# First loads in halves on two queues, and two moves in the last batch of a graph-attention kernel

## The chip, the cores and the metric

One NeuronCore of a Trainium2 chip runs the whole kernel. The metric is the time of one execution on the device in microseconds (us). An execution with the hardware profiler also leaves a trace of every instruction and every DMA transfer.

## The reference

For each of 16 graphs the input is x (512 nodes by 512 features, fp32); one adjacency matrix `adj` (512 by 512, zeros and ones) serves as the mask for all of them.

```python
z_l = x @ W_lang.T ;  z_g = x @ W_grav.T ;  v = x @ W_V.T
zn  = z_l / max(norm(z_l), 1e-8)
A_l = max(zn @ zn.T, 0) * not_eye
d2  = max(sq + sq.T - 2 * z_g @ z_g.T, 0)          # sq = row sums of z_g**2
A_g = exp(-d2 / (2 * sigma**2)) * not_eye
K_l = A_l * adj / max(row_sum(A_l * adj), 1e-8)    # K_g likewise from A_g
K   = w_l * K_l + (1 - w_l) * K_g                  # w_l = sigmoid(gate_logit)
out = layernorm(x + (K @ v) @ W_O.T)               # over features, eps 1e-5
```

## The kernel before, in words

Each 512 by 512 matrix is four row tiles of 128 partitions by 512 (T = 4). Every fp32 operand of a product is split into a high part (a copy on ScalarE) and a low part (a subtraction on VectorE), and a product is three TensorE passes: high by high, high by low, low by high (`product_step`, lines 345 to 349). A projection of one row tile is so 12 matmuls of 512 columns, 4 blocks of the contraction by 3 passes. W_V and W_O are multiplied once, at the start, to `wvo`; then u = x wvo and the result is K u.

Every engine has its own list of instructions, in an order written out by hand, and they meet through semaphores. TensorE's results go through a ring of four PSUM banks (`ring`), in an order that the lists `BATCH` and `LAST` (lines 63 to 71) fix; before a tile takes a bank, TensorE waits until the tile four places earlier has been read (`claim_bank`, on the semaphore `evacuated`). Four further banks (`g_bank`) hold the Gram matrices, and, at the start, transposes.

**The start.** TensorE runs `WARM_UP` matmuls on a tile of zeros (lines 388 to 390); each appears as two passes in the trace. Meanwhile SP loads x of the first graph in four column blocks of 256 KB (lines 276 to 278), then W_lang, W_V, W_O, two scalars and the adjacency matrix; ScalarE's queue loads W_grav in four column blocks (lines 606 to 608). In the program W_grav's tile `wg_nat` is the buffer `al`, x's is `y`, and the trace shows those names. A block holds 128 columns of all four row tiles. As soon as a block is in (`x0_loaded[k]`, `wg_loaded[k]`, lines 398 to 401), TensorE transposes its four 128 by 128 pieces (line 342); ScalarE and VectorE split the result (lines 627, 799). TensorE's order is: the first blocks of x and W_grav, the second blocks of both, the products of the first blocks (`start_zg_first`, lines 415 to 427), and so on block by block.

**The last two graphs** (`last_two`) run interleaved, as there is no next graph whose projections could fill TensorE. VectorE's list for them is lines 1110 to 1184. For the very last graph it masks the Gram matrix of z_l and sums its rows (`mask_al`), makes four small scales of 128 by 4 from the sums (`scale_of_al`, lines 936 to 949), and combines each row tile of both kernels into K (`combine`, line 954). TensorE transposes each row tile of K (`transpose_k`, lines 509 to 513, waiting for `k_ready`), and multiplies it by u (`aggregate`). In between VectorE writes the low parts of u's tiles (`lo`, line 773).

After a tile of K u, VectorE adds the residual x (line 985), takes sums for the layer norm (`row_sums`, line 992), makes mean and variance (`statistics`, lines 998 and 1000), GpSimd raises the variance to the power -1/2 (line 1222), and VectorE normalises (`normalise`, line 1004); SP stores the row tile (line 268). The very last row tile is done in two column halves: residual (line 1014), sums (line 1019), shared statistics (lines 1025, 1027), two normalising passes (line 1032), and one store of 128 KB each, from SP and from ScalarE's queue (line 244). The program ends when all stores have landed.

The list of VectorE for this end, before the change:

```python
s.residual_half(1, 0)
s.normalise(1, T - 2)
s.row_sums_half(1, 0)
s.residual_half(1, 1)
s.row_sums_half(1, 1)
s.statistics_of_halves(1)
for h in range(2):
    s.normalise_half(1, h)
```

Of the kernel before, what the change touches and what calls it, by code (L numbers as in the profile page):

```python
# [39 lines left out]
P = 128  # L40
# [3 lines left out]
RING = 4  # L44
Q = 32

WARM_UP = 7

# [51 lines left out]
def graph_attention(nc, x, adj, w_lang, w_grav, w_v, w_o, gate_logit, log_sigma, out):  # L102
    B, N, D = x.shape
    T = N // P
# [5 lines left out]
    x_rows = x.rearrange("b (t p) d -> b p t d", p=P)  # L110
# [5 lines left out]
    def natural(w):  # L116
        return w.rearrange("(t p) d -> p t d", p=P)

    with ExitStack() as ctx:
# [14 lines left out]
        y = sb("y", [P, T, D])  # L134
# [102 lines left out]

        SP_PARTS, ACT_PARTS = (0, 1), (2, 3)

        def store_last_half(engine, h):  # L240

            c = slice(h * (D // 2), (h + 1) * (D // 2))
            engine.wait_ge(half_done, h + 1)
            engine.dma_start(out_rows[B - 1][T - 1][:, c], y_last[:, T - 1, c]).then_inc(stored, 16)
# [12 lines left out]
        @block.sync  # L257
        def _(sp):
            def load_blocks(tile, blocks, loaded):

                for a in range(QN):
                    sp.dma_start(tile[a * Q:(a + 1) * Q, :, :].rearrange("j k (c i) -> j k c i", i=Q),
                                 blocks[a]).then_inc(loaded, 16)

            def store_rows(b, rows=y, row_tiles=range(T)):
                for i in row_tiles:
                    sp.wait_ge(y_done, b * T + (i + 1))
                    sp.dma_start(out_rows[b][i], rows[:, i, :]).then_inc(stored, 16)

            def load_residual(b):  # L270

                sp.wait_ge(stored, b * (16 * T))
                sp.dma_start(y[:, :, :], x_rows[b]).then_inc(y_loaded, 16)


            for k in range(T):
                sp.dma_start(y[:, :, k * P:(k + 1) * P], x_rows[0][:, :, k * P:(k + 1) * P])\
                    .then_inc(x0_loaded[k], 16)
            sp.dma_start(wl_nat[:, :, :], natural(w_lang)).then_inc(wl_loaded, 16)
            sp.dma_start(wv_nat[:, :, :], natural(w_v)).then_inc(wv_loaded, 16)  # L280
            load_blocks(wo_blocks, w_o_blocks, wo_loaded)
            sp.dma_start(gate_in, gate_logit.to_broadcast([P, 1])).then_inc(scalars_loaded, 16)
            sp.dma_start(sig_in, log_sigma.to_broadcast([P, 1])).then_inc(scalars_loaded, 16)
            sp.dma_start(mask[:, :, :], natural(adj)).then_inc(adj_loaded, 16)

            sp.wait_ge(wv_split, T)
            load_blocks(xb, x_blocks[1], xb_loaded)

            def turn_off(which, b, rows_done):

                g = ("g", "l").index(which)
                sp.wait_ge(rows_done, b * T + T)
                sp.dma_start(off_turned[g], off_wide).then_inc(off_stored, 16)
                fetch_off(sp, which, b, SP_PARTS)

            def turn_k(b):

                for i in range(T):
                    sp.wait_ge(k_blocks, b * T + (i + 1))
                    sp.dma_start(k_turned[i], ag[:, i, :]).then_inc(k_stored[i], 16)  # L300
                    if i:
                        fetch_k(sp, b, i - 1, SP_PARTS)
                fetch_k(sp, b, T - 1, SP_PARTS)

            def load_x(b):
                sp.wait_ge(whole_transposed, b * T)
                load_blocks(xb, x_blocks[b], xb_loaded)

            def batch(b, parity, stream):
                turn_off("g", b, gg_off)  # L310
                load_x(b + 2)
                turn_off("l", b, gl_off)
                if b:
                    load_residual(b)
                turn_k(b)
                store_rows(b)

            def last_two(b, stream):

                turn_off("g", b, gg_off)  # L320
                turn_off("l", b, gl_off)
                load_residual(b)
                sp.wait_ge(whole_transposed, b * T + 2 * T)
                sp.dma_start(y_last[:, :, :], x_rows[b + 1]).then_inc(y_last_loaded, 16)
                store_rows(b)
                store_rows(b + 1, y_last, range(T - 1))
                store_last_half(sp, 0)

            all_batches(sp, batch, last_two)
            sp.wait_ge(stored, 16 * (T * B + 1))  # L330

        @block.tensor
        def _(pe):
# [59 lines left out]
            def start_tile(kind, k):  # L393
                n = START.index((kind, k))
                if n >= T:

                    pe.wait_ge(start_evacuated, n - (T - 1))
                if kind == "xT":
                    pe.wait_ge(x0_loaded[k], 16)
                elif kind == "wgT":  # L400
                    pe.wait_ge(wg_loaded[k], 16)
                elif k == 0:
                    pe.wait_ge(wl_loaded, 16)
                src = {"xT": y, "wgT": wg_nat, "wlT": wl_nat}[kind]
                transposed(g_bank[n % T], [src[:, j, k * P:(k + 1) * P] for j in range(T)]).then_inc(start_ready, 1)
# [195 lines left out]
        def _(act):  # L601
# [1 line left out]
            act.wait_ge(neg_half_ready, 1)  # L603
            nc.scalar.activation(gate_1p, neg_half[:, 0:1], ACT.Exp).then_inc(table_loaded, 1)

            for k in range(T):
                act.dma_start(wg_nat[:, :, k * P:(k + 1) * P], natural(w_grav)[:, :, k * P:(k + 1) * P])\
                    .then_inc(wg_loaded[k], 16)

# [159 lines left out]
        def _(dve):  # L769
# [340 lines left out]
            def last_two(b, stream):  # L1110
                s = Steps(b, stream)
                until_scales(s)
                s.lo("zl", 1, 2, zl)
                s.combine(0, 0)
                s.lo("zl", 1, 3, zl)
                s.lo("u", 1, 0, u[1])
                for i in range(1, T):
                    s.combine(0, i)
                s.diagonals(1, gg_rows, 0.5, hsq, gg_diag, range(T - 1))
                s.lo("kT", 0, 0, kT)  # L1120
                s.diagonals(1, gg_rows, 0.5, hsq, gg_diag, [T - 1])
                s.lo("kT", 0, 1, kT)
                s.residual(0, 0)
                s.row_sums(0, 0)
                s.exponents_row(1)
                s.exponent(1, 0)
                s.lo("kT", 0, 2, kT)
                s.exponent(1, 1)
                s.lo("kT", 0, 3, kT)
                s.exponent(1, 2)  # L1130
                s.exponent(1, 3)
                s.statistics(0, 0)
                s.mask_ag(1, 0)
                s.residual(0, 1)
                s.row_sums(0, 1)
                s.mask_ag(1, 1)
                s.normalise(0, 0)
                s.statistics(0, 1)
                s.mask_ag(1, 2)
                s.diagonals(1, gl_rows, 1.0, nsq, gl_diag)  # L1140
                s.clamp_norms(1)
                s.mask_ag(1, 3)
                s.scale_of_ag(1)
                s.normalise(0, 1)
                s.residual(0, 2)
                s.repeat_row("r", 1)
                s.scale_first_mask(1)
                s.mask_al(1, 0)
                s.mask_al(1, 1)
                s.lo("u", 1, 1, u[1])  # L1150
                s.mask_al(1, 2)
                s.mask_al(1, 3)
                s.lo("u", 1, 2, u[1])
                s.scale_of_al(1)
                s.combine(1, 0)
                s.combine(1, 1)
                s.row_sums(0, 2)
                s.lo("u", 1, 3, u[1])
                s.combine(1, 2)
                s.lo("kT", 1, 0, kT)  # L1160
                s.combine(1, 3)
                s.residual(0, 3)
                s.lo("kT", 1, 1, kT)
                s.row_sums(0, 3)
                s.statistics(0, 2)
                s.statistics(0, 3)
                s.normalise(0, 2)
                s.normalise(0, 3)
                for i in range(T - 1):
                    s.residual(1, i)  # L1170
                    s.row_sums(1, i)
                    if i + 2 < T:
                        s.lo("kT", 1, i + 2, kT)
                    s.statistics(1, i)
                    if i:
                        s.normalise(1, i - 1)
                s.residual_half(1, 0)
                s.normalise(1, T - 2)
                s.row_sums_half(1, 0)
                s.residual_half(1, 1)  # L1180
                s.row_sums_half(1, 1)
                s.statistics_of_halves(1)
                for h in range(2):
                    s.normalise_half(1, h)

# [80 lines left out]
```

## Time and profile before

| | us |
|---|---|
| median of 3 runs | 964.87 |
| lowest and highest of the 3 | 963.5, 964.89 |
| the profiled execution, its time | 964.01 |
| the profiled execution, span from the first to the last instruction | 962.2 |

| engine | busy, us | share of the span |
|---|---|---|
| TensorE (matmul) | 954.2 | 99% |
| TensorE (weight load) | 827.1 | 86% |
| VectorE | 699.2 | 73% |
| ScalarE | 323.2 | 34% |
| GpSimd | 146.1 | 15% |

The times are for the whole launch, the span for the instructions alone; the difference of 1.8 us lies around them. In the rows below, PE is TensorE's matmuls, PEld its weight loads, DVE VectorE, ACT ScalarE, POOL GpSimd, SP SyncE; a q behind the name means the engine's queue that issues DMAs. All times in them count from the first instruction. A matmul's end is modelled, so the start of the next instruction says more than the end of the last. Idle time stands in square brackets with what ended it.

### The profile page before, as it was taken

To read this page: it belongs to the slowest core of one execution; us is meant where nothing else is said; L and a number is where in the kernel's file an instruction comes from. 1 tells how busy PE (TensorE), PEld (TensorE's weight loads), DVE (VectorE), ACT (ScalarE), POOL (GpSimd) and SP (SyncE) were. 2 spreads that over 40 slices of the span, in tenths; PEclk is the share of its full clock that TensorE was granted. 3 is DMA by queue.
4 is the path that set the end of the run, shared out by engine and by line. 5 is a ranking of instruction groups with operands and counts; after the bars stand their busy time and mean duration, and the time that the engine had idled before them with its cause. 6 is when DMAs were issued, how large, how long until landed. Compare 5 with 4: busy or idle time off the path is not lost.

```text
span 962.2 us, 13252 instructions
## 1 busy us (share of the span) xinstructions
PE 954.2 (99%) x4806; PEld 827.1 (86%) x4806; DVE 699.2 (73%) x1962; ACT 323.2 (34%) x632; POOL 146.1 (15%) x155
## 2 busy tenths in 40 slices
PE   9999999999999999999999999999999999999997
PEld 8888888988888888888988889888888888889886
DVE  4467868767786776858777686777868778687588
ACT  5343243232432424243232432424233232432341
POOL 2002120021200212111021200212001121200231
PEclk9999999999999999999999999999999999999999
DMA  8322363442534434353442534524354432631301
GB/s 219 88 63 74 106 148 101 113 156 82 125 110 115 148 95 113 112 129 123 121 135 90 137 99 110 164 87 122 100 134 129 119 125 86 152 100 66 121 22 66
DMA packets 217456, 108.35 MB, mean 113 GB/s; under 512 B 140720, under 2 KB 189104, under 8 KB 217392
## 3 DMA queue, kind: packets, MB, share of 16 engines
q1 hardware_dynamic: 190368, 93.09, 34.8%
q10 hardware_dynamic: 27024, 14.43, 5.1%
q8 instruction: 38, 0.62, 0.3%
q14 instruction: 26, 0.21, 0.1%
HBM read 64.23 MB, written 43.25 MB: 112 GB/s over the span
## 4 chain that ended last, share of the span: by engine, by line
PE 98%; DMA 1%; DVE 1%; issue 0%; ACT 0%; POOL 0%; POOLq 0%; ACTq 0%; DVEq 0%
PE ring L347 24%; PE ring L348 24%; PE ring L349 24%; PE g_bank L347 8%; PE g_bank L349 8%; PE g_bank L348 8%; PE g_bank L342 1%; DMA off_turned<-off 0%; PE ring L342 0%; PE ring L500 0%; PE g_bank L390 0%; DMA off<-off_turned 0%; PE g_bank L385 0%; PE ring L421 0%; PE ring L424 0%
## 5 line engine op out<-in xcount | busy, mean ns | idle before, releaser
L773 DVE TENSOR_TENSOR zg_lo<-ring,zg_hi 128x512 fp32r<-128x512 f32 x64 | 43.9, 689 | 104.4 <-ACT zg_hi L613 104.4
L1222 POOL TENSOR_TENSOR rstd<-var_eps,neg_half 128x1 f32<-128x1 f32 x64 | 41.3, 646 | 420.1 <-DVE var_eps L1000 417.9
L347 PE MATMUL ring<-xT_hi,wlT_hi 128*128 128x512 f32 x256 | 101.1, 395 | 0.0
L347 PE MATMUL ring<-xT_hi,wgT_hi 128*128 128x512 f32 x252 | 100.2, 398 | 0.0
L348 PE MATMUL ring<-xT_lo,wlT_hi 128*128 128x512 f32 x256 | 99.7, 389 | 0.0
L349 PE MATMUL ring<-xT_hi,wlT_lo 128*128 128x512 f32 x256 | 99.7, 389 | 0.0
L347 PE MATMUL ring<-wvo_hi,xT_hi 128*128 128x512 f32 x256 | 99.7, 389 | 0.0
L348 PE MATMUL ring<-wvo_lo,xT_hi 128*128 128x512 f32 x256 | 99.6, 389 | 0.0
L349 PE MATMUL ring<-wvo_hi,xT_lo 128*128 128x512 f32 x256 | 99.6, 389 | 0.0
L348 PE MATMUL ring<-xT_lo,wgT_hi 128*128 128x512 f32 x252 | 98.5, 391 | 0.0
L349 PE MATMUL ring<-xT_hi,wgT_lo 128*128 128x512 f32 x252 | 98.3, 390 | 0.0
L1215 POOL TENSOR_TENSOR mask_r<-mask,row 128x512 f32<-128x512 f32 x63 | 80.2, 1306 | 52.3 <-DVE row L868 52.3
L347 PE MATMUL g_bank<-zl_hi 128*128 128x384 f32 (+1 forms) x256 | 79.1, 309 | 0.9 <-DVE ag L877 0.9
L349 PE MATMUL g_bank<-zg_hi,zg_lo 128*128 128x384 f32 (+1 forms) x256 | 79.1, 309 | 0.0
L349 PE MATMUL g_bank<-zl_hi,zl_lo 128*128 128x384 f32 (+1 forms) x256 | 79.1, 309 | 0.0
L347 PE MATMUL g_bank<-zg_hi 128*128 128x384 f32 (+1 forms) x256 | 79.1, 309 | 0.0
L348 PE MATMUL g_bank<-zg_lo,zg_hi 128*128 128x384 f32 (+1 forms) x256 | 79.0, 309 | 0.0
L348 PE MATMUL g_bank<-zl_lo,zl_hi 128*128 128x384 f32 (+1 forms) x256 | 79.0, 309 | 0.0
L1209 POOL TENSOR_TENSOR r<-nsq_max,neg_half 128x4 f32<-128x4 f32 x16 | 16.9, 1057 | 317.8 <-DVE nsq_max L909 317.8
L613 ACT ACTIVATE zl_hi<-ring 128x512 fp32r<-128x512 f32 x64 | 37.8, 592 | 79.5 <-PE ring L349 79.5
L773 DVE TENSOR_TENSOR zl_lo<-ring,zl_hi 128x512 fp32r<-128x512 f32 x64 | 43.4, 680 | 28.4 <-ACT zl_hi L613 28.4
L613 ACT ACTIVATE zg_hi<-ring 128x512 fp32r<-128x512 f32 x64 | 38.3, 598 | 67.5 <-PE ring L349 65.5
(145 smaller groups left out, 2214.8 us busy)
## 6 DMA issues: line engine op xcount, KB each, us to landing
xb<-in_x_dram SPq DMA_DIRECT2D x60, 256.0 KB, 4.7
out_dram<-y SPq DMA_DIRECT2D x60, 256.0 KB, 2.0
k_turned<-ag SPq DMA_DIRECT2D x56, 256.0 KB, 2.5
y<-in_x_dram SPq DMA_DIRECT2D x14, 1024.0 KB, 7.0
off_turned<-off SPq DMA_DIRECT2D x30, 384.0 KB, 2.3
al<-k_turned SPq DMA_DIRECT2D x112, 64.0 KB, 2.2
al<-k_turned ACTq DMA_DIRECT2D x112, 64.0 KB, 2.7
off<-off_turned SPq DMA_DIRECT2D x60, 96.0 KB, 2.4
```

What stands on the lines that cost most here:

```text
L342: last = nc.tensor.transpose(bank[:, j * P:(j + 1) * P], blk, ident[:, :])
L347: nc.tensor.matmul(psum, lh, rh, start=k == 0, stop=False)
L348: nc.tensor.matmul(psum, lh, rl, start=False, stop=False)
L349: return nc.tensor.matmul(psum, ll, rh, start=False, stop=k == T - 1)
L613: nc.scalar.activation(pair[0][:, i, :], bank[:, :], ACT.Copy).then_inc(hi_written, 1)
L773: nc.vector.tensor_tensor(pair[1][:, i, :], bank[:, :], pair[0][:, i, :].bitcast(F32), ALU.subtract).then_inc(evacuated, 1)
L1209: nc.gpsimd.tensor_tensor(r[:, :], nsq_max[:, :], neg_half[:, :], ALU.pow).then_inc(r_ready, 1)
L1215: nc.gpsimd.tensor_tensor(mask_r[:, i, :], mask[:, i, :], row[:, :], ALU.mult)\
L1222: nc.gpsimd.tensor_tensor(rstd[:, i:i + 1], var_eps[:, i:i + 1], neg_half[:, 0:1], ALU.pow)\
```

## The change

There are three edits.

The first blocks of x and W_grav are no longer loaded whole by one queue each. SP loads row tiles 0 and 1 of x's first block and then the same of W_grav's; ScalarE's queue loads row tiles 2 and 3 of both. TensorE waits for two arrivals on each (32 in place of 16). The other three blocks stay as they were, behind these. `WARM_UP` goes from 7 to 6.

In the list of VectorE for the last graph, the low part of u's tile 2 moves behind the scales and the first `combine`.

At the end the normalising pass of row tile 2 moves from between the two half tiles to behind their statistics.

```diff
-WARM_UP = 7
+WARM_UP = 6
...
+        def load_first_block(engine, rows):
+
+            t = slice(rows[0], rows[-1] + 1)
+            engine.dma_start(y[:, t, 0:P], x_rows[0][:, t, 0:P]).then_inc(x0_loaded[0], 16)
+            engine.dma_start(wg_nat[:, t, 0:P], natural(w_grav)[:, t, 0:P]).then_inc(wg_loaded[0], 16)
...
-            for k in range(T):
+            load_first_block(sp, (0, 1))
+            for k in range(1, T):
                 sp.dma_start(y[:, :, k * P:(k + 1) * P], x_rows[0][:, :, k * P:(k + 1) * P])\
                     .then_inc(x0_loaded[k], 16)
...
-                    pe.wait_ge(x0_loaded[k], 16)
+                    pe.wait_ge(x0_loaded[k], 16 if k else 32)
                 elif kind == "wgT":
-                    pe.wait_ge(wg_loaded[k], 16)
+                    pe.wait_ge(wg_loaded[k], 16 if k else 32)
...
-            for k in range(T):
+            load_first_block(act, (2, 3))
+            for k in range(1, T):
                 act.dma_start(wg_nat[:, :, k * P:(k + 1) * P], natural(w_grav)[:, :, k * P:(k + 1) * P])\
                     .then_inc(wg_loaded[k], 16)
...
                 s.mask_al(1, 3)
-                s.lo("u", 1, 2, u[1])
                 s.scale_of_al(1)
                 s.combine(1, 0)
+                s.lo("u", 1, 2, u[1])
                 s.combine(1, 1)
...
                 s.residual_half(1, 0)
-                s.normalise(1, T - 2)
                 s.row_sums_half(1, 0)
                 s.residual_half(1, 1)
                 s.row_sums_half(1, 1)
                 s.statistics_of_halves(1)
+                s.normalise(1, T - 2)
                 for h in range(2):
                     s.normalise_half(1, h)
```

## Rows read from the trace of the kernel before

**Rows 1.** The page, the chain that ended last: shares of the span by engine.

```profile
PE 98%; DMA 1%; DVE 1%; issue 0%; ACT 0%; POOL 0%; POOLq 0%; ACTq 0%; DVEq 0%
```

**Rows 2.** Timeline of the start: start us, us, engine, line, operation, out<-in, xcount.

```profile
0.81 2.09 SPq L277 DMA_DIRECT2D y<-in_x_dram  x4
...
0.94 1.55 ACTq L607 DMA_DIRECT2D al<-in_L_gnn_W_grav_dram  x3
...
1.12 3.35 PE L390 MATMUL g_bank<-zeros 128*128 128x128 f32 x14 [1.12 <-DVE zeros L795]
...
4.18 0.74 PEld L342 LDWEIGHTS g_bank<-ident,y 128*128 128x128 f32 x4
...
4.91 0.75 PEld L342 LDWEIGHTS g_bank<-ident,al 128*128 128x128 f32 x4
...
5.88 0.42 PEld L342 LDWEIGHTS g_bank<-ident,y 128*128 128x128 f32 x4 [0.22 <-DMA y<-in_x_dram]
...
6.57 0.42 PEld L342 LDWEIGHTS g_bank<-ident,al 128*128 128x128 f32 x4 [0.27 <-DMA al<-in_L_gnn_W_grav_dram]
...
15.68 2.19 ACT L624 ACTIVATE u_odd_hi<-xb 128x512 fp32r<-128x512 f32 x4 [0.52 <-DMA xb<-in_L_gnn_W_V_dram]
```

**Rows 3.** Tile views to 24 us, DMA to landing: x (tile y), then W_grav (tile al).

```profile
DMA to landing us min/median/max: 3.3/5.3/7.4
...
DMA to landing us min/median/max: 3.8/6.0/9.2
```

**Rows 4.** Stretches: each engine's busy share, then PEclk, DMA share, GB/s.

```profile
2.00:3.00 1.00, 1.00 (x7) 1.00 (x7) 0.00 (x0) 0.29 (x2) 0.00 (x0) 1.00 0.85 220
3.00:4.00 1.00, 1.00 (x6) 1.00 (x6) 0.00 (x0) 0.00 (x0) 0.00 (x0) 1.00 1.03 306
```

**Rows 5.** Timeline of the last graph, 938 to 945 us.

```profile
938.29 0.69 DVE L773 TENSOR_TENSOR u_odd_lo<-ring,u_odd_hi 128x512 fp32r<-128x512 f32 x1 [0.36 <-ACT u_odd_hi L613]
...
938.90 0.15 DVE L941 TENSOR_TENSOR deg<-sum_l,r 128x4 f32<-128x4 f32 x1
...
939.73 0.39 PE L348 MATMUL ring<-wvo_lo,xT_hi 128*128 128x512 f32 x1
...
939.96 0.39 PE L349 MATMUL ring<-wvo_hi,xT_lo 128*128 128x512 f32 x1
...
940.66 0.63 PE L342 MATMUL ring<-ident,al 128*128 128x128 f32 x4 [0.32 <-DVE al L954]
...
942.95 0.68 DVE L773 TENSOR_TENSOR kT_lo<-ring,kT_hi 128x512 fp32r<-128x512 f32 x1
...
944.24 0.48 PE L347 MATMUL ring<-u_odd_hi,kT_hi 128*128 128x512 f32 x1
```

**Rows 6.** The chain that ended last, in order of time, there: start us, us, what.

```profile
939.76 0.76 DVE al L954
```

**Rows 7.** Timeline of the end, from 955.9 us.

```profile
955.97 0.42 DVE L1014 TENSOR_TENSOR xb<-ring,xb 128x256 f32<-128x256 f32 x1
...
956.25 0.28 PE L349 MATMUL g_bank<-u_odd_hi,kT_lo 128*128 128x256 f32 x1
956.48 0.55 DVE L1004 TENSOR_SCALAR xb<-xb,mv,rstd 128x512 f32<-128x512 f32 x1
956.95 0.42 DVE L1019 BATCH_NORM_STATS2 bn_halves<-xb 128x6 f32<-128x256 f32 x1
957.28 0.41 DVE L1014 TENSOR_TENSOR xb<-g_bank,xb 128x256 f32<-128x256 f32 x1
...
959.24 0.74 DVE L1032 TENSOR_SCALAR xb<-xb,mv,rstd 128x256 f32<-128x256 f32 x2 [0.66 <-POOL rstd L1222]
959.68 0.33 SPq L244 DMA_DIRECT2D out_dram<-xb  x1
```

**Rows 8.** DMA issues by line, last 13 us: KB each, median us to landing.

```profile
out_dram<-xb SPq DMA_DIRECT2D x3, 256.0 KB, 2.0
out_dram<-xb SPq DMA_DIRECT2D x1, 128.0 KB, 1.7
```

## The prediction, before the result was known

> **What bounds the kernel now.** I read the chain of waits on the page first, then the timelines of the two stretches that the edits touch, the first 10 us and the last 35 us. The chain says that TensorE carries 98% of the span [rows 1]. So a microsecond saved on another engine counts only where TensorE waits, or after its last matmul. There are three such places.
>
> At the start TensorE follows the loads. Fourteen warm-up passes (seven matmuls, two passes each) fill 1.12 to 4.47 us, the four transposes of x's first block begin at 4.18, those of the weight's first block at 4.91. Then come two short waits that the view names itself: 0.22 us for x's second block, 0.27 us for the weight's second [rows 2]. SP issues a load every 0.52 us (2.09 for four), ACT at the same pace. The first block of x landed 3.3 us after its issue, at 4.1; the weight's 3.8 after, at 4.7 [rows 3]. From 3 us on the 16 DMA engines are full; only from 2 to 3 us is there some room, a share of 0.85 [rows 4].
>
> In the last batch TensorE stands once for DVE. After the final matmul of u (939.96) the next pass should start 0.23 us later, the distance between the two matmuls shown, at 940.19; the transposes of K begin at 940.66 [rows 5]. They wait for the first `combine`, which ran 939.76 to 940.52 [rows 6]. Ahead of it DVE first stood 0.36 us for ScalarE's half of u's tile 2, then did that tile's low part (a slot of 0.61 us, 938.29 to 938.90), and only then the four small scale operations (938.90 to 939.76) [rows 5, 6].
>
> The end is DVE's: two half tiles, statistics, a power on POOL, two normalising halves, two stores. Between them stands a whole-tile normalising pass of row tile 2, from 956.48 to the next start at 956.95, while later DVE idles 0.66 us for POOL [rows 7].
>
> **The change, part by part.**
>
> *Scales before the tile of u.* The scale operations need only the last masked sum. They move up by the idle 0.36 and the slot 0.61, together 0.97 us. `combine` ends at 939.55 instead of 940.52; with the 0.14 us that TensorE took to follow, the transposes could start at 939.69, before TensorE is free at 940.19. The wait goes: **-0.47 us**. The view's own idle figure of 0.32 goes by a modelled end and is the lower bound. What is late next? The low part of u's tile 2 falls in between the combines, and must be there before the transposes of K's row tile 1 reuse its bank, over 3 us later. DVE keeps the 0.36 us it no longer stands, so its later work comes that much earlier. The tightest follower is the low part of K's row tile 0: it ended at 943.63, its user started at 944.24 [rows 5]. Now about 943.27 and 943.77: 0.5 us of room left. The gain passes to the end.
>
> *The normalising pass behind the statistics.* The first half's sums then start when its residual is done, 956.39, in place of 956.95; with a semaphore's delay I take 0.02 more: 0.54 us earlier. The second half's residual would start at 956.74; its matmuls end at 956.53, so it need not wait. All up to the last stores moves by 0.54. DVE's idle 0.66 us for POOL began at 958.58 and now begins at 958.04; the moved pass (0.55) fits in it. But its tile's store of 256 KB now goes out on SP at about 958.6, half a microsecond ahead of the half stores, which were issued from 959.68 on and will be from 959.14 [rows 7]. SP's issue of 0.33 is through by then. On the DMA engines: 256 KB land 2.0 us after issue, 128 KB 1.7 [rows 8], so 128 KB are worth 0.3 us of engine time, 256 KB 0.6 (an estimate from these two rows). The lead is 0.54: the collision costs between nothing and 0.6 (all of the tile ahead of both halves), and since the lead nearly covers the need I take 0.1. **-0.44 us.**
>
> *Halves on two queues.* The four half loads carry the bytes of the two loads they replace. Each queue issues one more, 0.52 us, so x's second to fourth blocks and the weight's are issued that much later. What sets TensorE's pace is the landing of both second blocks, and ahead of these the same 1 MB has to move as before. The engines are full from 3 us on [rows 4], so an earlier first block buys no earlier second one. At best the two waits of 0.22 and 0.27 vanish: -0.5. At worst the extra issue shows in full: +0.5; that end also covers w_v, which ACT already awaits for 0.52 us [rows 2] and which is now one issue further back on SP. The nearest row is the full engines': **0**, with room for -0.15 from the 2 to 3 us stretch. The Trainium skill (DMA: Bandwidth & Descriptors, Issuing engines are not separate DMA queues) says that loads from two issuing engines share the same 16 DMA engines and save issue time only. By it the start gains nothing at all, by the row up to 0.15.
>
> *One warm-up fewer.* A seventh of 3.35 us, 0.48. TensorE is then free for x's first block at about 3.7. Whether that block is in by then hangs on the halves: if not, nothing moves; if so, its transposes (0.73 from 4.18 to the next group's start at 4.91 [rows 2]) are through near 4.5 and TensorE waits for the weight, still due near 4.7. Both ways the second blocks decide: 0.
>
> **Sum.** -0.47 - 0.44 + 0 = -0.91 us. The profiled execution has a span of 962.2 us and 1.8 us around it, 964.01 in all: it becomes 963.10. That execution lies 0.86 below the median of the runs shown (964.87) and 0.51 above their lowest. From the middle of the four executions (964.44) the sum gives 963.5, my forecast.
>
> **Rivals.**
>
> *Clock later, slower.* Four weight loads took 0.74 us at 4.18, and 0.42 at 5.88 [rows 2]: the engine stepped from its lower level (1.2 GHz) to the upper (2.4) in between, some 4.4 us after its first warm-up. The granted-clock column reads 1.00 even at 2 to 3 us [rows 4], so I go by the pace. With a warm-up gone, TensorE has a hole before the weight's first block, some 0.3 us. If that hole made the 4.4 us count anew from 4.9 on, full pace would come at 9.3, and the work from 6.57 on would run at half pace for 2.7 us: 1.35 lost. Sum +0.44: 964.9 from the same middle, slower than before. For it: the hole is new and just ahead of the step. Against: it is short, and the engine works at its lower level on both sides of it. It decides where x's second transposes still take the long time. The Trainium skill (TensorE: Matmul & The Clock Gate, What's actually happening) says that sustained activity releases the clock, and that the moment differs between runs; no run here shows what a hole does.
>
> *The tail is eaten.* The 256 KB store stands fully ahead of the halves, 0.6 of 0.54 given back; -0.47 is left: 964.0. For it: same queue, same engines. Against: the lead of 0.54.
>
> *The loads help.* Both queues carry early, second blocks land 0.5 sooner: -1.41, 963.0. For it: room at 2 to 3 us. Against: full engines afterwards.
>
> *The reorder does nothing*, if DVE then meets a later wait for TensorE's last tile of u: -0.44, 964.0. Against: that low part already stood behind two combines.
>
> **How the numbers follow.** Forecast 0.60, clock later 0.13, tail eaten 0.10, loads help 0.12, no reorder gain 0.05. The executions shown lie from 0.9 below to 0.5 above their middle. The range is 963.5 with 1.1 below (loads help, 0.5, and most of that scatter) and 1.4 above (clock later): 962.4 to 964.9. A measurement of this kernel tells about 0.2% (1.9 us) from no change: faster means under 962.9, slower over 966.8. No sum above reaches either without scatter on top: faster 0.10, same 0.87, slower 0.03.
>
> **What would show it.** TensorE should go from u to K's transposes without a pause near 940, and DVE's first `combine` should end near 939.5. The two normalising halves should start 0.54 us sooner after the last matmul, the pass of row tile 2 lying in POOL's wait. The transposes of both second blocks should begin near 5.9 and 6.6 as before, the first at the upper pace. I am wrong if those two move by over 0.3 us, if the lower pace lasts past 6.5 us, or if the last stores land later after their issue than 1.7 us by much more than 0.1.

## The result, and the profile after

The changed kernel takes 967.31 us (median of 6 runs, 963.81 to 968.51), the kernel before beside it 964.59 (6 runs, 963.5 to 964.89). The ratio is 1.0029, 95% interval [1.0018, 1.0039]: slower by some 2.7 us, where 963.5 had been forecast and 964.9 was the upper end of the range. The profiled execution of after is the shortest of its six: 963.81 us, span 961.9, against 964.01 and 962.2 of before. It is read for where each part went, not for the total.

**The start.** The timeline of the changed kernel (SP's and TensorE's rows, columns as in [rows 2]; the last row is from the same view of TensorE alone):

```profile
0.81 0.43 SPq L243 DMA_DIRECT2D y<-in_x_dram  x1
...
1.12 2.93 PE L397 MATMUL g_bank<-zeros 128*128 128x128 f32 x12 [1.12 <-DVE zeros L803]
...
1.30 0.45 SPq L244 DMA_DIRECT2D al<-in_L_gnn_W_grav_dram  x1
...
1.80 1.57 SPq L284 DMA_DIRECT2D y<-in_x_dram  x3
...
3.73 0.77 PEld L349 LDWEIGHTS g_bank<-ident,y 128*128 128x128 f32 x4
...
5.34 0.71 PEld L349 LDWEIGHTS g_bank<-ident,al 128*128 128x128 f32 x4 [0.85 <-DMA al<-in_L_gnn_W_grav_dram]
...
7.36 0.42 PEld L349 LDWEIGHTS g_bank<-ident,y 128*128 128x128 f32 x4 [1.31 <-DMA y<-in_x_dram]
...
8.22 0.71 PE L428 MATMUL ring<-xT_hi,wgT_hi 128*128 128x512 f32 x2
```

x's first transposes begin 0.45 us earlier than in [rows 2] (3.73 for 4.18). Everything after is later: the weight's first block is awaited for 0.85 us, x's second for 1.31 (0.22 before), and the first product starts at 8.22, 1.24 us later than in before's timeline (6.98):

```profile
6.98 1.17 PE L421 MATMUL ring<-xT_hi,wgT_hi 128*128 128x512 f32 x4
```

The stretches say why. First before's 4 to 5 us, which [rows 4] left out, then the stretches of after (columns as in [rows 4]: the last three are PEclk, DMA share and GB/s):

```profile
4.00:5.00 1.00, 1.00 (x7) 0.99 (x6) 0.00 (x0) 0.00 (x0) 0.00 (x0) 1.00 1.11 333
```

```profile
2.00:3.00 1.00, 1.00 (x7) 1.00 (x7) 0.00 (x0) 0.29 (x2) 0.00 (x0) 1.00 0.85 252
3.00:4.00 1.00, 1.00 (x6) 1.00 (x6) 0.00 (x0) 0.00 (x0) 0.00 (x0) 1.00 1.03 268
4.00:5.00 1.00, 0.90 (x5) 0.50 (x3) 0.00 (x0) 0.07 (x1) 0.00 (x0) 1.00 0.65 155
5.00:6.00 1.00, 0.66 (x3) 0.66 (x4) 0.43 (x1) 0.53 (x1) 0.00 (x0) 1.00 1.06 311
```

Until 4 us the two kernels move nearly the same (520 KB after, 526 before, the GB/s of the two rows summed). From 4 to 5 us the DMA engines of after have a hole: share 0.65 and 155 GB/s, where before has 1.11 and 333. That is 178 KB, 0.53 us at before's rate, in which loads are queued and not moved.

**The last batch.** The timeline of after there, for [rows 5, 6]:

```profile
938.48 0.16 DVE L949 TENSOR_TENSOR deg<-sum_l,r 128x4 f32<-128x4 f32 x1
...
939.36 0.75 DVE L962 SCALAR_TENSOR_TENSOR al<-al,scale_l,ag 128x512 f32<-128x512 f32 x1
...
940.03 0.68 DVE L781 TENSOR_TENSOR u_odd_lo<-ring,u_odd_hi 128x512 fp32r<-128x512 f32 x1
...
940.50 0.39 PE L356 MATMUL ring<-wvo_hi,xT_lo 128*128 128x512 f32 x1
...
940.73 0.49 PE L349 MATMUL ring<-ident,al 128*128 128x128 f32 x3
```

The final matmul of u starts at 940.50, the transposes of K 0.23 later, with no wait named. In [rows 5] that distance is 0.70: the 0.47 is gone. The first `combine` ends at 940.11, 0.39 us before that matmul; in before it ended 0.56 after it.

**The end.** The timeline of after for [rows 7], then one row of before that was not shown:

```profile
956.29 0.28 PE L356 MATMUL g_bank<-u_odd_hi,kT_lo 128*128 128x256 f32 x1
956.46 0.43 DVE L1027 BATCH_NORM_STATS2 bn_halves<-xb 128x6 f32<-128x256 f32 x1
...
958.02 0.54 DVE L1012 TENSOR_SCALAR xb<-xb,mv,rstd 128x512 f32<-128x512 f32 x1
958.18 0.78 POOL L1230 TENSOR_TENSOR rstd<-var_eps,neg_half 128x1 f32<-128x1 f32 x1 [1.70 <-DVE var_eps L1035]
958.99 0.73 DVE L1040 TENSOR_SCALAR xb<-xb,mv,rstd 128x256 f32<-128x256 f32 x2 [0.43 <-POOL rstd L1230]
959.43 0.33 SPq L250 DMA_DIRECT2D out_dram<-xb  x1
```

```profile
958.66 0.54 POOL L1222 TENSOR_TENSOR rstd<-var_eps,neg_half 128x1 f32<-128x1 f32 x1 [2.21 <-DVE var_eps L1027]
```

The last matmul starts at 956.29 in after and at 956.25 in before [rows 7]. Counted from it, POOL's power starts 1.89 us later in after and 2.41 in before, 0.52 sooner. But it takes 0.78 us instead of 0.54, and so the normalising halves start only 0.29 sooner (2.70 against 2.99) and the span ends 0.26 sooner (5.65 against 5.91). The stores, for [rows 8], from the same view of after:

```profile
out_dram<-xb SPq DMA_DIRECT2D x1, 128.0 KB, 1.7
out_dram<-xb ACTq DMA_DIRECT2D x1, 128.0 KB, 1.8
```

The first landing is the 1.7 of before: the 256 KB store that now stands just ahead costs next to nothing. Of the 0.29 that the halves gain, 0.26 is left at the end.

**Why this profiled execution isn't slower.** TensorE also pauses in the middle of the span, for a turned Gram matrix that comes back by DMA, by amounts that differ from trace to trace (near 303 us 0.8 to 1.6 us in eight of the traces taken for this document, and nothing in after, halves_only and others). TensorE's timeline, one row of before and one of after:

```profile
302.80 0.44 PE L347 MATMUL g_bank<-zl_hi 128*128 128x384 f32 x1 [0.91 <-DVE ag L877]
```

```profile
477.22 0.44 PE L354 MATMUL g_bank<-zl_hi 128*128 128x384 f32 x1 [0.39 <-DVE ag L885]
```

After is 1.2 us behind before until 303 us, 0.14 ahead behind before's pause there, 0.52 behind from 477 us on, and, with the 0.47 of the last batch, 0.04 behind at the last matmul. The 0.26 of the tail puts it ahead. The start's loss is covered here by a pause that happened to fall on before: that 963.81 lies near the forecast is luck.

### The profile page after: what moved, and what is told of

It is laid out like the page before. It is cut to its first block, busy times and chain, and to the rows that moved or that the text cites. A ratio compares the mean times of both kernels' runs of the same rounds, so it can differ in the third digit from the quotient of the medians.

```text
span 961.9 us, 13250 instructions
## 1 busy us (share of the span) xinstructions
PE 953.6 (99%) x4804; PEld 826.9 (86%) x4804; DVE 699.3 (73%) x1962; ACT 323.1 (34%) x632; POOL 146.5 (15%) x155
## 4 chain that ended last, share of the span: by engine, by line
PE 98%; DMA 1%; DVE 0%; issue 0%; SPq 0%; POOLq 0%; ACT 0%; POOL 0%; DVEq 0%
PE ring L354 24%; PE ring L355 24%; PE ring L356 24%; PE g_bank L354 8%; PE g_bank L356 8%; PE g_bank L355 8%; DMA y<-in_x_dram 1%; PE g_bank L349 0%; DMA off<-off_turned 0%; PE ring L507 0%; PE ring L349 0%; PE g_bank L392 0%; PE ring L428 0%; PE ring L431 0%; PE ring L434 0%
```

## The experiments

Ratios are against the kernel before on the same chip, with 95% intervals. Where TensorE's first transposes of the second blocks and its first product begin, in the profiled execution of each kernel:

| kernel | DMA share 4 to 5 us | x's second block | weight's second | first product | median us, ratio |
|---|---|---|---|---|---|
| before | 1.11 | 5.88 | 6.57 | 6.98 | 964.4 to 964.7 |
| after | 0.65 | 7.37 | 7.86 | 8.22 | 967.31, 1.0029 |
| after_again | 0.73 | 6.75 | 7.24 | 7.60 | 966.14, 1.0017 |
| after_third | 0.59 | 7.20 | 7.70 | 8.12 | 965.38, one run |
| halves_only | 0.59 | 7.88 | 8.37 | 8.73 | 967.12, 1.0028 |
| warm6_only | 1.18 | 5.87 | 6.61 | 7.02 | 964.74, 1.0003 |
| moves_only | 1.16 | 6.12 | 6.97 | 7.35 | 963.5, 0.999 |
| halves_own_queue | 0.77 | 7.36 | 7.92 | 8.34 | 965.47, 1.0011 |
| x_split_only | 1.06 | 6.18 | 8.84 | 9.34 | 966.41, 1.0022 |
| halves_fillers | 0.63 | 7.37 | 8.36 | 8.77 | 966.39, 1.0023 |
| tiny_second | 0.26 | 7.96 | 8.87 | 9.58 | 969.16, 1.0045 |
| all_halves | 1.00 | 6.25 | 7.49 | 7.91 | 965.7, 1.0015 |
| wide_halves | 1.01 | 6.78 | 7.21 | 7.63 | 965.06, 1.0007 |
| pass_last | 1.14 | 6.07 | 6.75 | 7.16 | 963.13, one run |

One trace does not give the start's loss to a tenth. Before, warm6_only, pass_last and moves_only load alike, and their first products start at 6.98, 7.02, 7.16 and 7.35; in moves_only x's second transposes still ran at the lower pace (1.04 us for the four, 0.66 in before). Nor is the loss complete at the first product. At the first matmul of z_l's Gram matrix, at 69.67 us in before, these four lie 0, 0.72, 0.33 and 0.98 us behind before, the three traces of the changed kernel 1.08 to 1.59, halves_only 2.14, all_halves 2.01, wide_halves 0.67. What the halves cost is therefore judged by the times, and the traces show where.

**Which part costs.** Three kernels each do one part of the change.

*halves_only*: the loads in halves, seven warm-ups, no moves.

```diff
+            load_first_block(sp, (0, 1))
+            for k in range(1, T):
...
+            load_first_block(act, (2, 3))
+            for k in range(1, T):
```

> The four half loads alone, with seven warm-ups and VectorE's list as before. Theory L (the halves: each queue has one more transfer to start, the DMA engines run short between 4 and 5 us, both second blocks land over 1 us later): 1.2 us above before at the least, 965.8, and up to 968.5 if TensorE's new pauses also cost it its upper clock level; second blocks' transposes start near 7.4 and 7.9, not 5.9 and 6.6. Theory W (the missing warm-up is what costs): no change, 964.6.

967.12 us (8 runs), 1.0028 [1.0018, 1.0039]. The halves alone cost 2.4 us. Less the 1.2 that the two moves give (moves_only, below) that leaves 1.2; the changed kernel beside it on the same chip (after_again) is 1.4 above before, so no other part is needed there. TensorE's row, and the stretch (views as for after):

```profile
7.88 0.66 PE L349 MATMUL g_bank<-ident,y 128*128 128x128 f32 x4 [1.75 <-DMA y<-in_x_dram]
```

```profile
4.00:5.00 1.00, 1.00 (x7) 1.00 (x6) 0.00 (x0) 0.00 (x0) 0.00 (x0) 1.00 0.59 171
```

*warm6_only*:

```diff
-WARM_UP = 7
+WARM_UP = 6
```

> Six warm-ups instead of seven, the loads and VectorE's list as before. Theory L: no change within 0.5 us, 964.6, since the second blocks land when they did. Theory W: the step to the upper clock level comes later in some executions, 966 to 968 and a scatter of some us like that of the changed kernel.

964.74 us (11 runs), 1.0003 [0.9994, 1.0011]: nothing, the first product at 7.02 for 6.98.

*moves_only*: both moves in VectorE's list, nothing else.

```diff
-                s.lo("u", 1, 2, u[1])
                 s.scale_of_al(1)
                 s.combine(1, 0)
+                s.lo("u", 1, 2, u[1])
...
-                s.normalise(1, T - 2)
...
                 s.statistics_of_halves(1)
+                s.normalise(1, T - 2)
```

> Both moves in VectorE's list, the start as before. Both theories: 0.9 to 1.0 us below before, 963.6, with before's narrow scatter; TensorE passes from u to K's transposes without a pause, and the last two normalising passes start 0.5 us sooner after the last matmul. If the moves themselves cost something outside the profiled run, it shows here.

963.5 us (11 runs), 0.999 [0.9981, 0.9999]: 1.2 us faster by medians, with an interval that ends just below 1. The pause near 940 us is gone, the span ends 5.64 us after the last matmul starts. This version has a lower median than both before and the changed kernel.

*after_again*, the changed kernel once more beside these:

> The changed kernel once more, for a second trace and more times. Theory L: the DMA share between 4 and 5 us is again well under 1, and the second blocks' transposes start again later than 7 us; 967.3 with a scatter of 2 us. If the late landing of the first trace was an accident, they start near 6 and 6.6 and the time is under 964.

966.14 us (11 runs), 1.0017 [1.0008, 1.0025]. It is 2.6 us above moves_only; the single trace is 0.62 us late at its first product.

**What the halves do.** *tiny_second*: whole blocks as before, but one of the two scalar loads (0.5 KB) stands second in each queue.

```diff
+                if k == 0:
+                    sp.dma_start(gate_in, gate_logit.to_broadcast([P, 1])).then_inc(scalars_loaded, 16)
...
+                if k == 0:
+                    act.dma_start(sig_in, log_sigma.to_broadcast([P, 1])).then_inc(scalars_loaded, 16)
```

> Whole first blocks, seven warm-ups, VectorE's list as before; only the two scalar loads of 0.5 KB are issued earlier, one as the second transfer of SP, one as the second of ScalarE's queue. Theory Q (a queue feeds the DMA engines from two transfers at a time, so a small one among the first two leaves too few bytes in flight): the engines run short after the first blocks, between 4 and 5.5 us, the second blocks start only about 1 us after the first blocks have landed, their transposes come near 7.2 and 7.8, and the time is 1.2 to 2.4 above before, 966 to 967. Theory I (only the extra issue of 0.5 us counts): transposes at most 0.5 later, 965.2. Theory S (what costs is a block spread over two queues): no change, 964.7.

969.16 us (5 runs), 1.0045 [1.0033, 1.0057]. The stretches of this kernel, and the DMA issues of its first 12 us (KB each, median us to landing):

```profile
4.00:5.00 1.00, 1.00 (x9) 0.99 (x8) 0.00 (x0) 0.00 (x1) 0.00 (x0) 1.00 0.26 29
5.00:6.00 1.00, 0.40 (x4) 0.16 (x2) 0.37 (x1) 1.00 (x2) 0.00 (x0) 1.00 0.43 90
```

```profile
scal<-in_L_gnn_gate_logit_dram SPq DMA_DIRECT2D x1, 0.5 KB, 4.2
```

The 0.5 KB take 4.2 us to land and the engines stand nearly still (29 GB/s from 4 to 5 us) until then. All this is beyond every forecast, and the granted clock falls too: after TensorE stood 2.56 us for x's second block, its column reads 0.50 from 8 to 11 us. The run shows how dear a small load is there, but not by which theory: these loads are also made of packets of 4 bytes, 128 each, which in the trace come spread from 3.5 to 6 us.

*halves_own_queue*: halves, but x's two on SP and the weight's two on ACT.

```diff
+            for t in (slice(0, 2), slice(2, 4)):
+                engine.dma_start(tile[:, t, 0:P], rows[:, t, 0:P]).then_inc(loaded, 16)
...
+            load_first_block(sp, y, x_rows[0], x0_loaded[0])
...
+            load_first_block(act, wg_nat, natural(w_grav), wg_loaded[0])
```

> Seven warm-ups, VectorE's list as before; x's first block in two halves both on SP, the weight's in two halves both on ScalarE's queue. Theory Q and theory I: as bad as the halves on two queues, near 967, with a dip of the DMA share between 4 and 5 us. Theory S: no change, 964.7, no dip.

965.47 us (11 runs), 1.0011 [1.0003, 1.002]. The hole is there (0.77), so it does not come from loading one block by two queues; it is smaller, and so is the cost by the median (1.0 us), though in its trace the first product is 1.36 us late.

*x_split_only*: x's first block in halves on two queues, the weight's whole on ACT.

```diff
+            engine.dma_start(y[:, t, 0:P], x_rows[0][:, t, 0:P]).then_inc(x0_loaded[0], 16)
...
+            load_first_block(sp, (0, 1))
+            for k in range(1, T):
...
+            load_first_block(act, (2, 3))
             for k in range(T):
```

> Seven warm-ups, VectorE's list as before; only x's first block in halves on the two queues, the weight's blocks whole on ScalarE's queue. Theory Q: one half (128 KB) and one whole block (256 KB) are in flight per queue, the dip is small or gone, x's second block lands earlier than before (near 5), the weight's second block no later than 0.5 after before's 6.5; the time 964.7 to 965.7. Theory S: at least half of the 2.4 us that the halves cost, 966.

966.41 us (12 runs), 1.0022 [1.0013, 1.0031]. There is no hole (1.06), and x's second block is nearly as early as before, but the weight's is 2.3 us late. The time is the one of theory S, but a block spread over two queues is not what costs, as halves_own_queue loses without one; theory Q misses the weight's block and the time. TensorE's timeline, then the stretches behind it:

```profile
6.18 0.60 PE L348 MATMUL g_bank<-ident,y 128*128 128x128 f32 x4
8.84 0.85 PE L348 MATMUL g_bank<-ident,al 128*128 128x128 f32 x4 [2.06 <-DMA al<-in_L_gnn_W_grav_dram]
```

```profile
9.00:10.00 1.00, 1.00 (x6) 0.91 (x6) 0.00 (x0) 0.27 (x1) 0.00 (x0) 0.59 1.07 366
10.00:11.00 1.00, 1.00 (x4) 0.81 (x3) 0.64 (x1) 0.32 (x1) 0.00 (x0) 0.50 1.08 368
...
13.00:14.00 1.00, 1.00 (x7) 0.81 (x6) 0.00 (x0) 0.00 (x0) 0.00 (x0) 1.00 1.06 374
```

SP's queue, which has half a block less in front, runs ahead, and x's later blocks take their share of the engines while the weight's second waits behind a half and a whole on ACT. The Trainium skill (DMA: Bandwidth & Descriptors, Queues, rings and completion order) says that each engine takes turns between the queues that have work, a packet at a time; these landings agree. And here a second cost shows: after TensorE stood 2.06 us, the granted clock falls to 0.50, the lower level, and the engine runs at 1.2 GHz until between 12 and 13 us.

*halves_fillers*: halves_only with five matmuls on zeros between the transposes, so that TensorE stands less.

```diff
+                for _ in range((2, 3, 0, 0)[n]):
+                    nc.tensor.matmul(ring[3][:, 0:P], zeros[:, :], zeros[:, :], start=True, stop=True)
```

> The four halves on two queues, seven warm-ups, VectorE's list as before, and five more matmuls on zeros in TensorE's new pauses (two behind x's first transposes, three behind the weight's). Theory C (in the executions that are not profiled the pauses cost TensorE its upper clock level): the time falls from 967.1 to 966 or less, and the scatter narrows. Theory Q and the others: no change, 967, as the fillers end before the second blocks land.

966.39 us (11 runs), 1.0023 [1.0015, 1.0032]. The mean granted clock was 0.997 or below in none of these 11 executions, nor in any of 80 of the kernel before or 22 of warm6_only and moves_only; it was in 2 of 8 of halves_only, 5 of 18 of the changed kernel, 3 of 12 of x_split_only, 2 of 11 of halves_own_queue, 3 of 10 of all_halves and 3 of 5 of tiny_second. So with the fillers no execution shows such a fall, and the halves still cost 1.9 us. What the clock adds is not measured: the intervals of halves_only and halves_fillers overlap, theory C's 966 is missed, and the longest execution, 969.01, has a mean of 0.999. The mean also misses a late first step to the upper level: in one_queue_whole, below, it is 0.999, while the weight loads of x's transposes still take 0.23 us at 15.6 us, the lower pace:

```profile
L342 PEld LDWEIGHTS g_bank<-ident,y x8: 230/230/230, 4.1 to 15.6; 128*128 128x128 f32 x8
```

**Why the engines run dry.** Two probes of one queue alone, with ACT's loads held back until x has landed (so their times, 975.69 and 976.91, say nothing of the halves): *one_queue_whole* loads x in whole blocks, *one_queue_halves* in eight halves.

```diff
+            act.wait_ge(x0_loaded[T - 1], 16)
```

and, in one_queue_halves, with a wait for 32 there and in TensorE,

```diff
+                for t in (slice(0, 2), slice(2, 4)):
+                    sp.dma_start(y[:, t, k * P:(k + 1) * P], x_rows[0][:, t, k * P:(k + 1) * P])\
+                        .then_inc(x0_loaded[k], 16)
```

> A probe, not a better kernel: ScalarE's queue waits until all of x's first graph is in before it loads the weight, so SP's four whole blocks of 256 KB have the DMA engines to themselves. Theory Q (two transfers of a queue in flight; the third starts about 1.1 us after the first has landed): the third block's first bytes come near 4.3 us, the four blocks are in near 6.5. Theory G (a queue makes ready one transfer after another at a pace that goes with bytes) and theory I: four blocks follow without a pause at the engines' 300 GB/s, all in near 5.8.

> The same probe with SP's blocks as eight halves of 128 KB, the same bytes. Theory Q: two halves in flight, then a pause until the first has landed, so 256 KB per 2 us: x's last half lands 3 to 4 us later than in the probe with whole blocks, and the DMA share lies near 0.4. Theory G: the last half lands within 0.3 us of the whole blocks' time. Theory I (an issue of 0.5 us per transfer): eight issues end at 4.9, the last half lands near 6.5, 0.5 to 0.8 later, with a share near 0.85.

The stretch from 4 to 5 us, of one_queue_whole and then of one_queue_halves:

```profile
4.00:5.00 1.00, 1.00 (x7) 0.92 (x5) 0.00 (x0) 0.00 (x0) 0.00 (x0) 1.00 1.00 281
```

```profile
4.00:5.00 1.00, 0.81 (x7) 0.57 (x5) 0.00 (x0) 0.00 (x0) 0.00 (x0) 1.00 0.80 220
```

All of x is in at 6.57 us in whole blocks and at 8.31 in halves, 1.74 us later, which none of the three theories gives. By a count of the trace's packets the third load's first data move at 3.96 us (whole) and 3.14 (halves), in both 0.07 us after the first load has landed. So the 1.1 us of theory Q are not there. A limit of two loads without them would fit these two, but not the fourth half, whose data move by 3.71 us, before the second half has landed at 3.97. A queue of halves begins a new one every 0.5 to 0.6 us and keeps the engines at 0.76 to 0.80 from 2 to 5 us, and at 1.00 only from 5 to 6.

*after_third* and *pass_last* ran beside them.

> The changed kernel, a third trace. A dip of the DMA share between 4 and 5 us and second blocks' transposes near 7 us as in the two traces before; if this execution is one of the slower ones (966.5 and over), the excess over 963.8 shows either as a still later second block or as a stretch at the lower clock level in the first 15 us.

965.38 us in a single run: share 0.59 from 4 to 5 us, first product at 8.12. The hole is in each of the three traces of the changed kernel.

Two kernels were then made to say when there is a hole.

*all_halves*: every block in halves on both queues.

```diff
+            engine.dma_start(y[:, t, c], x_rows[0][:, t, c]).then_inc(x0_loaded[k], 16)
+            engine.dma_start(wg_nat[:, t, c], natural(w_grav)[:, t, c]).then_inc(wg_loaded[k], 16)
...
+            for k in range(T):
+                load_block(sp, k, slice(0, 2))
```

> Every block of x and of the gravity weight goes as two halves, one per queue (7 warm-ups, no moves of VectorE): only 128 KB transfers, so no whole block stands behind halves. Spacing (the next transfer's data begin about 0.5 us after the one before, whatever its size, and a half is moved in less): no hole at 4 to 5 us deeper than elsewhere, but a DMA share of 0.75 to 0.85 from 3 to 7 us; x's second block lands near 6.0, the weight's near 6.9, the time is 0.3 to 1.5 us above before. Late third (the third transfer of a queue waits for something about the first two, whatever its size): hole at 4.0 to 4.5 us as in the changed kernel, share 0.6 or less, second blocks at 6.7 or later, 2 us above before. Whole behind halves (only the bigger transfer is slow to begin): no hole, share 1.0 or more from 3 us on, second blocks at 5.8 and 6.5 as before the change, no difference in time.

965.7 us (10 runs), 1.0015 [1.0005, 1.0025]. The stretch, and TensorE's timeline:

```profile
4.00:5.00 1.00, 1.00 (x8) 0.78 (x7) 0.00 (x0) 0.00 (x0) 0.00 (x0) 1.00 1.00 296
```

```profile
6.25 0.66 PE L347 MATMUL g_bank<-ident,y 128*128 128x128 f32 x4 [0.70 <-DMA y<-in_x_dram]
7.49 0.66 PE L347 MATMUL g_bank<-ident,al 128*128 128x128 f32 x4 [0.59 <-DMA al<-in_L_gnn_W_grav_dram]
```

No hole: third loads that are halves begin in time, so "late third, whatever its size" falls, and so does a spacing that would cap the share at 0.85. "Whole behind halves" is right on the hole, wrong on the time: it is 1.3 us above before, and the first product is 0.93 us later than in before's trace (0.56 to 0.93 later than in the four with before's loads).

*wide_halves*: the first two blocks as one load of 256 columns, in row halves.

```diff
+            c = slice(0, 2 * P)
+            engine.dma_start(y[:, t, c], x_rows[0][:, t, c]).then_inc(x0_loaded[0], 16)
+            engine.dma_start(wg_nat[:, t, c], natural(w_grav)[:, t, c]).then_inc(wg_loaded[0], 16)
```

> The first two blocks of x and of the weight go as one load of 256 columns each, in row halves on two queues: the same four transfers in front as in the changed kernel, 256 in place of 128 KB each, in packets of 1 KB (7 warm-ups, no moves of VectorE). Spacing: four starts 0.5 us apart now carry 256 KB each, more than the engines move in that time, so no hole: share 1.0 or more from 3 to 7 us, and the megabyte of all four blocks is in by 5.8 to 6.3 us; x's first block is then in only with its second, near 5.0, and the transposes begin there; first products near 7, the time within 0.7 us of before. Late third: the third transfer of each queue begins near 4.5 as well, but behind 1 MB, so no hole either; it tells only whether bytes in front cover the late start. Whole behind halves: same. If the hole at 4 to 4.5 us is there all the same, share under 0.7, then it does not come from the size of the transfers in front, and all three fall.

965.06 us (10 runs), 1.0007 [0.9997, 1.0016], share 1.01 from 4 to 5 us. More bytes in the same four loads cover the late start, or the packets of 1 KB do: the run changes both. The first product is 0.65 us later than in before's trace, as the first blocks are in only with the second, and the time is not clear of before's.

So the loss at the start has two parts that come apart: a hole when two whole blocks are begun behind four half loads (gone in all_halves and wide_halves), and the division of full engines between two queues, by which the weight's second block shares them with x's later ones. The second part has no experiment that removes it alone, but the packets show it. The first megabyte, as much as the first two blocks of x and of the weight hold, has moved by 5.62 us in before (5.71 to 5.84 in the other three with its loads), 5.66 in x_split_only, 5.78 in all_halves and 6.23 in after. The weight's second block lands at 6.52, 8.80, 7.45 and 7.63. In after the hole is thus some 0.6 of its 1.1 us; in x_split_only and all_halves the megabyte is nearly in time, but part of it belongs to x's later blocks.

Why whole blocks start so slowly behind four halves is open. SP's begins at 3.74 us in after, but its queue moves only 38 KB from 3.8 to 4.4 us (100 KB in all_halves, where a half stands third), and ACT's begins at 4.5. In x_split_only whole blocks stand second behind a half on each queue and begin at 2.9 and 3.3, and there is no hole.

**The tail.** *pass_last*: moves_only, with the normalising pass of row tile 2 behind the two halves, so that DVE is idle beside POOL's power.

```diff
                 for h in range(2):
                     s.normalise_half(1, h)
+                s.normalise(1, T - 2)
```

> Both moves, but the normalising pass of row tile 2 goes behind the two normalising halves, so that VectorE is idle while GpSimd raises the variance to its power. Theory V (the power takes 0.78 us beside a running VectorE pass and 0.54 alone, and that is why the tail gained 0.27 and not 0.54): the power takes 0.54 again and the first normalising half starts 0.23 us sooner after TensorE's last matmul than with the moves, 2.45 instead of 2.70. If the 0.78 has another cause it stays. The end comes later all the same, by 0.5 or more, since the store of row tile 2 now goes last.

963.13 us in a single run. Its timeline at the end (last matmul at 954.79):

```profile
956.68 0.54 POOL L1222 TENSOR_TENSOR rstd<-var_eps,neg_half 128x1 f32<-128x1 f32 x1 [1.70 <-DVE var_eps L1027]
957.25 0.74 DVE L1032 TENSOR_SCALAR xb<-xb,mv,rstd 128x256 f32<-128x256 f32 x2 [0.66 <-POOL rstd L1222]
...
958.85 0.45 SPq L244 DMA_DIRECT2D out_dram<-xb  x1
```

The power is back at 0.54 us, and the halves start 2.46 us after the last matmul, the full 0.53 sooner than in before. But the row tile's store now goes out first on SP and late, the half behind it only at 958.85, and the span ends 6.50 us after the last matmul. So DVE's pass beside the power is what slowed it, and moving it away costs more than it gives. Not every pass does: beside a residual (L985) the power took 0.54 us in before, at 950.80. The Trainium skill (SBUF — State Buffer, Who interferes with whom) says that VectorE in its two-port modes uses a pair of ports that GpSimd shares, and that whichever comes second is blocked for the other's whole instruction. The runs agree in direction, not in full: of the 0.38 us in which both run in after, the power lost 0.24. Whether the pass ran in such a mode, no run here shows.

## Why the prediction was wrong

- *"Halves on two queues: 0", bounds -0.5 to +0.5*: this is the step that failed. In its place stand 2.4 us in the time of halves_only, and at the first product +1.24, +0.62 and +1.14 us in three traces of the changed kernel and +1.75 in halves_only's (0 to +0.37 in traces with before's loads). The second blocks' transposes, which were to stay within 0.3 us of 5.9 and 6.6, came at 7.37 and 7.86. The premise "the engines are full from 3 us on" was read from before's rows and taken to hold after the change; the changed loads empty them from 4 to 5 us (0.65 for 1.11). The premise "ahead of these the same 1 MB has to move" left out that engines shared by two queues also move what stands behind. The upper bound counted one issue, 0.52 us; the load's way from issue to landing had no term. By the rule of the Trainium skill that the prediction cited (DMA: Bandwidth & Descriptors, Issuing engines are not separate DMA queues) the start gains nothing; the runs agree that there is no gain, and measure a loss.
- *Mid move, -0.47*: right, mechanism and size. TensorE's wait there is in all traces without this move, and in none with it.
- *Tail move, -0.44*: the 0.54 was right to 0.02 up to POOL's power. The mis-sized term is the price: 0.1 had been put on the stores, which cost some 0.03, and nothing on the power, which cost 0.24. Measured: -0.26. The pass "fits in" POOL's wait in time, but not beside it for nothing.
- *One warm-up fewer, 0*: right by warm6_only, 1.0003 [0.9994, 1.0011].
- *Clock later*: this rival did not come as it was told. In the three traces of the changed kernel x's second transposes run at the upper pace (weight loads 0.42 us for four), and one warm-up fewer alone never shows a fall of the clock. But pauses can cost it: in one_queue_whole TensorE stood from 5.3 to 14.2 us, ahead of the step, and at 15.6 it still ran at the lower pace; in x_split_only it stood 2.06 us behind the step, and the clock fell. After the 1.75 us of halves_only's trace it stayed up. In 5 of 18 executions of the changed kernel the mean clock shows a fall.
- *The sum of the two moves*: -0.73 by traces, against -1.2 between medians of moves_only and before, within its interval [0.9981, 0.9999].
- *Still open*: the 2.4 us of halves_only's median and its trace agree better than its time of 964.83 lets one think: it is 2.14 us behind before from 70 us on, and 1.3 us of that come back only because before pauses at 303 us and it doesn't. But the traced executions of after (963.81) and halves_only are the shortest of theirs, and what the longest ones lose (968.51 and 969.22, at mean clocks of 1.000 and 0.999), no trace here shows. Nor is it known why the first median of the changed kernel is 1.2 above its second.

## What to carry to other kernels

A row that shows full DMA engines holds for the loads as they stand: before loads are cut or reordered, ask what the queue moves next and whether it will have begun, and count the landing of the block that sets the pace, not of the first. An idle slot beside another engine's instruction is free only if the two don't slow each other: look for a row where the same instruction ran beside such work (POOL's power had such a row, 0.77 us at 955.67, in the trace of before). Keep parts of a change apart when they are tried: here two good moves, worth 0.7 us by traces and 1.2 by medians, were hidden under a bad change.

## What was not expected of the hardware

Four half loads in front of whole blocks left the DMA engines at a share of 0.65 for a microsecond with loads queued; two loads of 0.5 KB left them at 0.26. One queue of 128 KB loads kept them at 0.76 to 0.80 from 2 to 5 us, two queues of them at 0.95 to 1.00. POOL's power of 128 values took 0.54 us alone, 0.78 beside a normalising pass of VectorE of 128 by 512, and 0.54 beside a residual of the same size.
